# Expert stage: result stores issued by ScalarE instead of SyncE, and a new tile schedule for the parts of a group

## The edit

The store of an expert tile's result leaves SyncE's program and enters ScalarE's: behind the GELU of tile `n` stands the store of tile `n - 2`, and two stores stand behind the loop. The second variance of a group (in part 11 before) becomes a part of its own, 14. The parts get new tiles, and the groups of a batch begin 9, 8 and, in the second batch, 9 tiles apart (9, 9 and 10 before).

```diff
--- before.py
+++ after.py
@@ -475,9 +475,9 @@
     due_sums = [(16 + a * 150 // NT, a) for a in range(NT)]
 
 
-    SKEW = {"dve": {0: 0, 10: 1, 1: 2, 3: 4, 11: 5, 4: 7, 6: 9, 7: 10, 8: 11}, "act": {2: 3, 5: 8, 7: 10}, "pe": {2: 3, 3: 4, 5: 8, 6: 9, 8: 10},
-            "pool": {0: 1, 3: 5, 80: 11, 82: 12, 84: 13, 86: 14}, "sp": {1: 1, 2: 4, 3: 7, 5: 8}}
-    BEGIN = {0: (0, 9, 18), 1: (0, 10)}
+    SKEW = {"dve": {0: 0, 10: 1, 1: 3, 3: 5, 11: 6, 14: 7, 4: 8, 6: 11, 7: 12, 8: 13}, "act": {2: 4, 5: 9, 7: 11}, "pe": {2: 4, 3: 5, 5: 9, 6: 10, 8: 12},
+            "pool": {0: 2, 3: 7, 80: 13, 82: 14, 84: 15, 86: 15}, "sp": {1: 1, 2: 5, 3: 7, 5: 8}}
+    BEGIN = {0: (0, 9, 17), 1: (0, 9)}
     due_parts = {name: [[] for _ in range(TILES)] for name in SKEW}
     for name, skew in SKEW.items():
         for b, begins in BEGIN.items():
@@ -485,9 +485,9 @@
             for n, _, g, part in sorted(todo):
                 due_parts[name][n].append((g, part))
             if name in ("dve", "sp"):
-                due_parts[name][BOFF[b] + begins[-1] + 11].append((b + 1, "list"))
+                due_parts[name][BOFF[b] + begins[-1] + 13].append((b + 1, "list"))
             if name == "dve":
-                due_parts[name][BOFF[b] + begins[-1] + 12].append((b + 1, "places"))
+                due_parts[name][BOFF[b] + begins[-1] + 14].append((b + 1, "places"))
 
     ENDS = TILES + GT * (BATCHES[-1][1] - BATCHES[-1][0]) + 2
     due_rows = [[] for _ in range(ENDS + 4)]
@@ -690,11 +690,6 @@
                 r = sp.value_load(tile_r[0:1, n:n + 1].bitcast(I32), min_val=0, max_val=XE * SEG[b] - P)
                 sp.dma_start(x_t[:, n % 3, :], xs_dram[b][bass.ds(r, P), :]).then_inc(xs_in[n % 3], 16)
 
-        def store_tile(n):
-            b = batch_of[n]
-            sp.wait_ge(ye_done, n + 1)
-            sp.dma_start(y_dram[b][(n - BOFF[b]) * P:(n - BOFF[b] + 1) * P, :], y_t[:, n % 3, :]).then_inc(y_out[n % 3], 16)
-
         def load_x1(i):
             s = i % 4
             if i >= 4:
@@ -731,8 +726,6 @@
                     clear_ends(g)
                 else:
                     prepare(g, part)
-            if 1 <= n <= TILES:
-                store_tile(n - 1)
             if n + 3 in BOFF:
                 load_first(BOFF.index(n + 3))
             for i in due_rows[n - 3] if n >= 3 else ():
@@ -1266,6 +1259,11 @@
             act.wait_ge(xt_made4, n - 2)
             act.dma_start(x_t[:, n % 3, :], xs_dram[b][bass.ds(r, P), :]).then_inc(xs_in[n % 3], 16)
 
+        def store_tile(n):
+            b = batch_of[n]
+            act.wait_ge(ye_done, n + 1)
+            act.dma_start(y_dram[b][(n - BOFF[b]) * P:(n - BOFF[b] + 1) * P, :], y_t[:, n % 3, :]).then_inc(y_out[n % 3], 16)
+
         def hidden(n):
             act.wait_ge(h_made, n + 1)
             if n >= 2:
@@ -1300,8 +1298,12 @@
             if n + 3 < TILES and n + 3 >= BOFF[batch_of[n + 3]] + 3:
                 load_tile(n + 3)
             hidden(n)
+            if n >= 2:
+                store_tile(n - 2)
             if n + 2 < TILES:
                 take_w1(n + 2)
+        store_tile(TILES - 2)
+        store_tile(TILES - 1)
 
 
 
@@ -1757,6 +1759,7 @@
                 o.then(dve.tensor_tensor(gb[:, :, :], gb[:, :, :], gc[:, :, :], ALU.add))
                 dve.sem_inc(x1_ready, 1)
 
+            if part == 14:
                 variance(g, gb, 1.0 + LN_EPS, LN_EPS * LN_EPS)
             if part == 4:
                 xn2 = agg[:, tiles, 0:C]
@@ -1913,7 +1916,7 @@
         o.mark(dve.tensor_tensor(br[0:XE, :], br[0:XE, :], pbank[2][0:XE, C:C + 1], ALU.add))
         o.settle()
         dve.sem_inc(s_fold, 1)
-        for g, part in ((0, 1), (1, 0), (1, 10), (0, 3), (1, 1), (0, 11), (1, 12), (0, 4), (1, 13), (1, 11), (1, 4), (0, 6), (0, 7), (0, 8), (1, 6), (1, 8)):
+        for g, part in ((0, 1), (1, 0), (1, 10), (0, 3), (1, 1), (0, 11), (0, 14), (1, 12), (0, 4), (1, 13), (1, 11), (1, 14), (1, 4), (0, 6), (0, 7), (0, 8), (1, 6), (1, 8)):
             prepare(g, part)
         make_list(0)
         make_places(0)
```

## The program it belongs to

```python
xn = (x - mu) * rsqrt(var + EPS) * gamma + beta
logits = xn @ Wr + br
top_vals, top_idx = top_k(logits, 2)
w = softmax(top_vals)
for e in range(8):
    h = gelu(xn @ W1[e] + b1[e])
    y = y + (h @ W2[e] + b2[e]) * w_full[..., e]      # zero weight where e is not chosen
x = x + y
```

## Baseline

| what | value |
|---|---|
| median of 3 runs | 3505.87 us (3505.22 to 3507.92) |
| the profiled execution's own time | 3508.23 us |
| its span in the trace | 3506.5 us |
| PE busy | 2735.7 us (78%) |
| DVE busy | 2730.7 us (78%) |
| ACT busy | 1935.1 us (55%) |
| POOL busy | 2194.5 us (63%) |
| mean granted clock of TensorE | 0.932 |

### One profiled run, no edit

The page is one execution under the profiler, slowest core; times in us unless marked ns, Lnnn a source line. Parts: engine busy times, 40 slices in busy tenths (PEclk is TensorE's granted clock), DMA queues, the critical chain, the costliest instruction groups (busy, mean ns, idle before and its releaser), DMA issues. The chain is left out here.

```text
span 3506.5 us, 80190 instructions
## 1 busy us (share of the span) xinstructions
PE 2735.7 (78%) x17657; PEld 1960.4 (56%) x17657; DVE 2730.7 (78%) x6375; ACT 1935.1 (55%) x5742; POOL 2194.5 (63%) x2438
## 2 busy tenths in 40 slices
PE   3888736767777767779999999999986548888994
PEld 1433314444444444447777777777764336776994
DVE  8999998988989989988888888888876745555132
ACT  3877724444444444446666666666653125655773
POOL 5887747777777777776667676766767232324043
PEclk8888869999999999999999999999997769999997
DMA  2222215565555555555545554555555534445264
GB/s 59 100 92 98 91 65 153 145 158 141 142 153 142 144 147 140 145 146 128 130 128 130 132 135 128 132 129 127 134 123 127 162 113 126 131 146 162 71 194 118
DMA packets 326432, 452.92 MB, mean 129 GB/s; under 512 B 79021, under 2 KB 261483, under 8 KB 326053
## 3 DMA queue, kind: packets, MB, share of 16 engines
q0 software_dynamic: 85552, 236.37, 25.3%
q1 hardware_dynamic: 217896, 194.32, 19.9%
q10 hardware_dynamic: 22860, 20.83, 2.2%
HBM read 366.49 MB, written 84.82 MB: 129 GB/s over the span
## 5 line engine op out<-in xcount | busy, mean ns | idle before, releaser
L883 POOL DMA_INDIRECT room<-table,room x1564 | 1534.1, 981 | 598.4 <-issue 405.1
L2044 PE MATMUL bank<-room 128*128 128x260 f32 x3520 | 889.5, 397 | 327.5 <-issue 285.8
L2044 PEld LDWEIGHTS bank<-room 128*128 128x128 f32 x3520 | 649.7, 195 | 442.5 <-issue 359.1
L1563 DVE TENSOR_TENSOR room<-room,bank 128x1024 f32<-128x1024 f32 x440 | 533.8, 1213 | 3.6 <-ACT bank L1106 1.9
L1580 DVE TENSOR_TENSOR room<-bank,room 128x1024 f32<-128x1024 f32 x392 | 476.8, 1216 | 0.0
L1099 ACT ACTIVATE spare<-away,ones 128x512 bf16<-128x512 bf16 x440 | 317.6, 722 | 56.0 <-ACT away L1096 9.7
L1106 ACT ACTIVATE bank<-room 128x16 f32<-128x16 f32 x440 | 81.3, 185 | 469.7 <-DVE room L1557 452.1
L1882 DVE TENSOR_TENSOR planes<-bank,spare 128x256 f32<-128x256 f32 x119 | 50.5, 425 | 345.5 <-PE bank L2240 301.4
L1096 ACT ACTIVATE away<-spare,minus_p 128x512 bf16<-128x512 bf16 x440 | 313.9, 713 | 0.9 <-DMA spare<-rows_dram 0.7
L1533 DVE TENSOR_TENSOR room<-iota_f,row_step 128x512 f32<-128x512 f32 x440 | 302.1, 687 | 0.4 <-DVE row_step L1478 0.3
L2078 PE MATMUL bank<-ident,room 128*128 128x128 f32 x1764 | 236.1, 279 | 33.3 <-DVE room L1583 32.7
(11 more groups left out here) (319 smaller groups left out, 4734.6 us busy)
## 6 DMA issues: line engine op xcount, KB each, us to landing
spare<-rows_dram SPq DMA_DIRECT2D x440, 128.0 KB
room<-table,room POOLq DMA_INDIRECT x1564
kv_dram<-room SPq DMA_DIRECT2D x49, 324.0 KB, 2.2
room<-kv_dram SPq DMA_DIRECT2D x196, 81.0 KB
y_dram<-planes SPq DMA_DIRECT2D x119, 128.0 KB, 1.7
room<-xs_dram ACTq DMA_DIRECT2D x110, 128.0 KB, 2.2
q_dram<-room SPq DMA_DIRECT2D x49, 192.0 KB, 1.9
room<-q_dram SPq DMA_DIRECT2D x196, 48.0 KB
```

The costliest lines, as they stand in the source:

```text
L883: pool.indirect_dma_start(G[:, k.slot, u, :], None, table, bass.IndirectOffsetOnAxis(ap=ixbuf[:, k.slot, u:u + 1].bitcast(I32), axis=0)).t ...
L1563: dve.tensor_tensor(Gw[:, h, :, 0:C].rearrange("p u (h d) -> p u h d", h=GH), G[:, bass.ds(slot, 1), :, 0:C].rearrange("p a u (h d) -> p ( ...
L2044: ins = pe.matmul(pbank[1 + h][:, 0:TW], OH[:, s, u, :], Gw[:, h, u, :], start=(u == 0), stop=(u == U - 1))
```

## A guess before measuring

The prediction took TensorE to set the time, with about 60 us idle over some 400 us of group preparations. Its terms, 27 + 4 - 4 - 2, gave about 25 us less: 3481 us, range 3466 to 3498.

## Measured

| | kernel before | kernel after |
|---|---|---|
| median | 3505.87 us (3503.38 to 3509.64, 11 runs) | 3515.39 us (3513.69 to 3522.66, 11 runs) |
| the profiled execution's own time | 3508.23 us | 3518.91 us |
| its span in the trace | 3506.5 us | 3517.1 us |

A forecast was written before the change was run, and what follows sets the result against it.

The forecast's parts named there:

- TensorE waits for VectorE's first norm: At four groups' first transposes TensorE waits 30.2 us in all for VectorE; the new tiles remove about 27 us.
- these 27 us count whole: In the forecast's sum, the 27 us of removed first-norm waits enter in full as time saved.
- a clock nearer 1.00 and VectorE's other results: In stretches with preparations, VectorE's other late results and a granted clock above 0.90 to 0.95 give 4 us more.
- the third group, eight tiles behind the second, still has a clash: At the first norm, the third group keeps a clash, so about 27 of the 30.2 us go.
- the first batch's end costs one tile, 3.8 us: The next batch's first tile waits for the last group's scatters; ranks move from tile 29 to 30, adding about 3.8 us.
- the second batch has room for later ranks: In the second batch, ranks one tile later were claimed to fit; no cost was put in the sum.
- the store on ScalarE costs 1 or 2 us: One more DMA issue per tile, covered by ScalarE's 0.76 us wait before each GELU; 1 or 2 us lost.
- The way to the other side that the forecast named: In-order store holds ScalarE, W1 copy late: 0.4 us in each of 119 tiles, about 3529 us; slower by over 0.2%: 0.07.

## Looking back

### Why the prediction was wrong

The forecast was 25 us less; the kernel takes 9.5 us more. The main cause is the new tiles of the parts: with them alone, and the stores left on SyncE, the kernel took 3513.28 us beside 3503.66 us, 9.6 us more. Within them it is the late end of a group's schedule: the ranks stand two tiles further behind the start of their group than before. With the top two, the weights, the ranks and the scatters of every group one tile earlier, all else as in the kernel after, it took 3507.11 us beside 3505.88 us; by the ratios to the kernel before (1.0004 and 1.0029) 8.8 us of the loss are gone. Which of these four parts counts most was not tried.

In what follows the first norm and the second norm are those of the attention's sum and of the residual sum, each with transposes of TensorE behind it, and tiles 0 to 63 are the expert tiles in which groups are prepared.

- **That TensorE waits for VectorE's first norm, 30.2 us, and that the new tiles take about 27 us of it away.** The mechanism was right: 2.2 us were left. **That these 27 us count whole, with no other wait coming in their place** but those priced at the first batch's end and at the stores (and some 3 us of clash), is the step that failed. TensorE's idle time from tile 0 to 63 was 58.8 us before, close to the 60 us that the forecast started from, and 60.9 us after; in the first batch it rose from 32.5 to 35.5 us. There two waits of 8.8 us went; in their place came 3.6 us more at the batch's end, 4.1 us for the second group's ranks, 3.5 us more in three waits for the second norm, 2.2 us for one first norm, 3.9 us for ScalarE's copies of the first transposes and 3.8 us around the top two and the exponential: 21 us for 17.6 us. One long part in each tile does not balance VectorE: with the bias add and the gap ahead of it, three such tiles took 5.72, 4.48 and 4.00 us, and TensorE's takes 3.74 us. In the forecast a part had only its own time.
- **That a clock nearer 1.00 and VectorE's other results give some 4 us more.** Wrong in sign. In the first batch the same 1158 instructions took 190.2 us instead of 184.8 us. Before, the low clock fell partly into the 8.8 us in which TensorE had nothing to do; after, with shorter waits of 2.17, 1.88 and 4.08 us, it fell onto heavy work: 16 instructions of an expert tile took 3.52 us instead of 1.95 us, and the 28 of a group's product 7.98 us instead of 6.22 us. With every group's top two to scatters one tile earlier, TensorE's idle time from tile 0 to 63 was 47.3 us, 11.5 us less than before, but its time only 1.6 us less (380.4 and 382.1 us), since the same instructions were busy for 333.1 us instead of 323.3 us.
- **That the third group, eight tiles behind the second, still has a clash**, taken as 3 us. Too small: its product waits 4.1 us for the second group's ranks, which stand in the same tile and on VectorE come late. With the two waits ahead of it and the clock it is 11.4 us, and against the 8.8 us of the old wait nothing is gained there.
- **That the first batch's end costs one tile, 3.8 us.** Right: the wait grew from 4.66 to 8.22 us. With the third group's top two to scatters alone one tile earlier it was 3.6 us; that kernel took 3510.04 us beside 3503.66 us, and its gain is within the noise.
- **That the second batch has room for later ranks.** True of its end, not of its middle: GpSimd's power of the variance for the last group's second norm stood behind the scatters of the group ahead, and TensorE waited 8.20 us there instead of 2.74 us.
- **That the store on ScalarE costs 1 or 2 us**, covered by its slack of 0.76 us in a tile. Right for this kernel by luck: with the new tiles the kernel with and without it agree (391.05 and 391.32 us from tile 0 to 63), but on the old tiles, with the slack that the forecast had read, the store alone made the kernel 13 us slower by the ratio (1.0037; 3518.73 us beside 3503.66 us). The way to the other side that the forecast named, ScalarE held by its store until VectorE is done, is real there, in the five tiles in which VectorE is late and not in all 119; it did not cause the measured outcome.

What stays open: which share of the 9.5 us is idle time and which is clock differs between executions, so the split of 3.0 and 5.4 us holds for the profiled ones. Why the stores cost nothing on the new tiles was not tried by itself; ScalarE's waits before its W1 copy are 24.3 us there and 54.1 us on the old tiles, which fits VectorE's bias adds being less late. The second variance as a part of its own, and the one tile that the first norm and the parts behind it moved, were not tried apart from the rest.

### What to carry to other kernels

When a schedule of parts is spread to take away a long wait, list for each part who waits for it further on (the scatters, the next group's product, the powers behind the scatters) and price its new place there; a wait that goes is worth its length only if nothing else was to end just behind it. A part costs an engine that also serves the main loop its own time plus the service and the gap around it: compare that sum with the loop's period. Test two changes apart even where they are made together: here the stores were free beside the new tiles and cost 13 us without them.

### What the hardware showed that was not expected

Short waits close together can cost more than their length. Behind one wait of 8.82 us the transposes took 3.45 us, some 1.2 us more than at full speed, but the next 16 instructions took 2.13 us and the 28 of the product 6.22 us, nearly full speed; the clock had fallen to 0.50 in the midst of the wait. Behind waits of 2.17, 1.88 and 4.08 us within some 16 us the same took 3.52 and 7.98 us, at 0.53 and 0.80 of the clock; during the wait of 4.08 us itself it still read 1.00. With the stores alone moved, four waits of 0.86, 0.99, 1.37 and 0.91 us, 1.9 us more in all than before, went with 1.4 us more in the 8 instructions behind them, at 0.69 instead of 1.00.

It is no fixed price. In the kernel after, behind the wait of 8.20 us in the second batch, the 8 instructions that follow the transposes took 5.69 us; in the kernel with the same tiles and the stores on SyncE, behind 8.33 us at the same place, they took 3.17 us. A saving of a few us of waits can therefore be smaller or larger than it looks in one trace.
